# Gate projection of a delta-rule layer: 64 weight columns held stationary over 512 tokens, then turned back to token rows

## What was changed

The 64 columns of the weights become the stationary operand and 512 tokens of `hT` pass over them, so that the products lie turned (64 gate columns by 2048 tokens) in four PSUM banks. VectorE copies each bank to `z` and adds the bias, which is now one scalar per partition. Then, for each of 16 tiles of 128 tokens, three products with `z` as the stationary operand and the 64 by 64 identity as the moving one turn it back to token rows: one in the order of the tokens, two of 64 tokens for the exchanged order. The copy to `gl` and the sigmoid to `beta` read the results in four pieces of 64 partitions each instead of one of 128. The order of the weights and of the bias in DRAM follows.

```diff
-            for b in range(B):
-                for c in range(NC3):
-                    for h in range(2):
-                        tok = slice(b * S + c * CH3, b * S + (c + 1) * CH3)
-                        for to, first, count in (((h, 0, 2),) if c % 2 == 0 else ((1 - h, 0, 1), (h, 1, 1))):
-                            cols = slice(first * PAIRS3, (first + count) * PAIRS3)
-                            o = ps[64 * to:64 * to + 64, b, c * 2 * PAIRS3 + cols.start:c * 2 * PAIRS3 + cols.stop]
-                            for k in range(KC):
-                                pe.matmul(o, hT[:, k, tok], wba[:, k, h, cols], start=(k == 0), stop=False, tile_position=(0, 64 * to))
-                            last = pe.matmul(o, core.ones[0:1, 0:CH3], dtb[0:1, h, cols], start=False, stop=True, tile_position=(0, 64 * to))
+            for n in range(T // BANK):
+                for k in range(KC):
+                    last = pe.matmul(ps[0:4 * PAIRS3, n, :], wba[:, k, :], hT[:, k, n * BANK:(n + 1) * BANK], start=(k == 0), stop=(k == KC - 1))
+                last.then_inc(zp, 1)
+            turn = core.ident[0:4 * PAIRS3, 0:4 * PAIRS3]
+            for t in range(NT):
+                pe.wait_ge(zd, t // 4 + 1)
+                b, cols = t // GC3, slice(t % GC3 * 4 * PAIRS3, (t % GC3 + 1) * 4 * PAIRS3)
+                pe.matmul(ps[:, TILES[0] + b, cols], z[:, t * P:(t + 1) * P], turn, start=True, stop=True)
+                for r in range(2):
+                    tok = slice(t * P + (1 - r) * CH3, t * P + (2 - r) * CH3)
+                    last = pe.matmul(ps[rows(r), TILES[1] + b, cols], z[:, tok], turn, start=True, stop=True, tile_position=(0, 64 * r))
             last.then_inc(bap, 1)
             pe.wait_ge(gl_r, 1)
-            pe.wait_ge(beta_r, 1)
+            pe.wait_ge(beta_r, 4)
...
-            act.wait_ge(va_r, 1)
-            act.activation(by_chunk(beta), part(0), ACT.Sigmoid).then_inc(beta_r, 1)
+            act.wait_ge(bap, 1)
+            act.wait_ge(va_r, 4)
+            for r in range(2):
+                for swapped in range(2):
+                    act.activation(by_tile(beta, r, r ^ swapped), part(r, swapped, 0, swapped), ACT.Sigmoid).then_inc(beta_r, 1)
...
             c = Chain(dve, own)
+            dve.wait_ge(load, 80)
+            for n in range(T // BANK):
+                dve.wait_ge(zp, n + 1)
+                dve.tensor_scalar(z[:, n * BANK:(n + 1) * BANK], ps[0:4 * PAIRS3, n, :], dtb[:, 0:1], None, ALU.add).then_inc(zd, 1)
             dve.wait_ge(bap, 1)
-            dve.tensor_copy(by_chunk(gl), part(1)).then_inc(va_r, 1)
-            dve.wait_ge(va_r, 1)
+            for r in range(2):
+                for swapped in range(2):
+                    dve.tensor_copy(by_tile(gl, r, r ^ swapped), part(r, swapped, 1, r)).then_inc(va_r, 1)
+            dve.wait_ge(va_r, 4)
```

More of the change, by code:

```diff
@@ L2092, in gates3, with part @@
     with Phase(core, "b3") as ph:
-        wba, dtb, na = ph.sb("wba", [P, KC, 2, 2 * PAIRS3]), ph.sb("dtb", [1, 2, 2 * PAIRS3]), ph.sb("na", [P, PAIRS3])
-        load, bap, beta_r, va_r, own, mag_r, ln_r, na_r, gl_r, sums, e_r = (
-            ph.sem(n) for n in ("load", "bap", "beta", "va", "own", "mag", "ln", "na", "gl", "sums", "e"))
+        wba, dtb, na = ph.sb("wba", [P, KC, 4 * PAIRS3]), ph.sb("dtb", [4 * PAIRS3, 1]), ph.sb("na", [P, PAIRS3])
+        z = ph.sb("z", [4 * PAIRS3, T])
+        load, zp, zd, bap, beta_r, va_r, own, mag_r, ln_r, na_r, gl_r, sums, e_r = (
+            ph.sem(n) for n in ("load", "zp", "zd", "bap", "beta", "va", "own", "mag", "ln", "na", "gl", "sums", "e"))
         block = ph.block()
         flat = lambda v: v[:].rearrange("p b i c -> p (b i c)")
-        by_chunk = lambda v: v[:].rearrange("p b i c -> p b c i")
+        rows = lambda r: slice(64 * r, 64 * r + 64)
+        by_tile = lambda v, r, par: v[rows(r)].rearrange("p b i (j a) -> p a b j i", a=2)[:, par]
         of_parity = lambda v, a: v[:].rearrange("p b i (j a) -> p a (b i) j", a=2)[:, a]
         COLS = B * PAIRS3 * NC3
-        part = lambda n: ps[:, 0:B, 0:NC3 * 2 * PAIRS3].rearrange("p b (c w i) -> p b c w i", c=NC3, w=2)[:, :, :, n, :]
+        TILES = (4, 6)
+        def part(r, swapped, w, head):
+            v = ps[rows(r), TILES[swapped]:TILES[swapped] + B, 0:GC3 * 4 * PAIRS3].rearrange("p b (j h w i) -> p h w b j i", h=2, w=2, i=PAIRS3)
+            return v[:, head, w]
         @block.sync
@@ L3107, in layout_attention3 @@
     cw = g("conv_w").reshape(3, PAIRS3, P, TAPS3)[[1, 0, 2]].transpose(2, 1, 0, 3)
-    wba = g("w_ba").reshape(PAIRS3, 2, 2, H).transpose(3, 1, 2, 0).reshape(KC, P, 2, 2 * PAIRS3).transpose(1, 0, 2, 3)
-    dtb = np.zeros((1, 2, 2 * PAIRS3), np.float32)
-    dtb[0, :, PAIRS3:] = g("dt_bias").reshape(PAIRS3, 2).T
+    wba = g("w_ba").reshape(PAIRS3, 2, 2, H).transpose(3, 1, 2, 0).reshape(KC, P, 4 * PAIRS3).transpose(1, 0, 2)
+    dtb = np.zeros((2, 2, PAIRS3), np.float32)
+    dtb[:, 1] = g("dt_bias").reshape(PAIRS3, 2).T
+    dtb = dtb.reshape(4 * PAIRS3, 1)
     c = np.zeros((P, NCONST3), np.float32)
```

## The computation

```python
ba = (hidden_states @ w_ba.T).reshape(Bsz, Sl, NH, 2)     # NH = 32: 64 columns in all
b, a = (ba[..., 0], ba[..., 1])
g = -jnp.exp(A_log) * jax.nn.softplus(a + dt_bias)
beta = jax.nn.sigmoid(b)
...
def step(Sstate, xs):
    q_t, k_t, v_t, g_t, b_t = xs
    Sstate = Sstate * jnp.exp(g_t)[..., None, None]
    kv = jnp.einsum('bhk,bhkv->bhv', k_t, Sstate)
    delta = (v_t - kv) * b_t[..., None]
    Sstate = Sstate + k_t[..., :, None] * delta[..., None, :]
    ...
```

## Where the time went without the edit

| what | before |
|---|---|
| median time | 5064.07 us |
| the profiled execution: its time, its span | 5072.44 us, 5070.4 us |
| busy: PE, weight load | 4314.5 us (85%), 2627.0 us (52%) |
| busy: DVE, ACT, POOL | 2256.2 us, 1796.4 us, 1150.8 us |
| mean granted TensorE clock | 0.87 |
| gate products in `gates3`, first and last start | 2759.2 us, 2843.2 us |
| barrier's end, first DMA issue of `heads3` | 2860.5 us |

### Its profile

How to read it: one execution, slowest core, us unless ns; L and a number is a source line. 1 busy time by engine, 2 the same in 40 slices (tenths; PEclk the granted TensorE clock), 3 DMA queues, 4 the chain that set the end, 5 groups by cost and what they waited for, 6 DMA issues and landing times. The chain is left out here.

```text
span 5070.4 us, 110954 instructions
## 1 busy us (share of the span) xinstructions
PE 4314.5 (85%) x45765; PEld 2627.0 (52%) x45824; DVE 2256.2 (44%) x3826; ACT 1796.4 (35%) x2794; POOL 1150.8 (23%) x1633
## 2 busy tenths in 40 slices
PE   7789869999967858779998789899988888889879
PEld 3233744544544634446466555555555555555547
DVE  5933244334443252431322255565556555555431
ACT  2057121221220113231110245555555555555431
POOL 2000110000015241310000144444444444444300
PEclk8689679999978967889998679998999998898878
DMA  1000000000021510000100000000000000000000
GB/s 43 1 1 1 26 33 1 9 9 0 3 86 52 173 52 0 0 21 0 51 0 5 9 7 9 8 8 8 8 8 8 8 8 8 8 8 8 6 13 17
DMA packets 37871, 91.96 MB, mean 18 GB/s; under 512 B 6914, under 2 KB 27173, under 8 KB 33920
## 3 DMA queue, kind: packets, MB, share of 16 engines
q1 hardware_dynamic: 27072, 69.45, 4.0%
q0 software_dynamic: 6144, 11.62, 0.8%
q10 hardware_dynamic: 4224, 4.19, 0.3%
HBM read 69.96 MB, written 20.45 MB: 18 GB/s over the span
## 5 line engine op out<-in xcount | busy, mean ns | idle before, releaser
L2426 PE MATMUL ps<-h_normT,h_w 128*128 128x512 f32 (+1 forms) x1008 | 456.1, 560 | 62.2 <-DVE h_xx L3001 55.9
L2943 DVE SCALAR_TENSOR_TENSOR h_cv<-h_raw,h_cw,h_cv 128x1023 f32<-128x1023 f32 (+2 forms) x288 | 371.3, 1299 | 22.3 <-ACT h_cv L2776 19.6
L3062 DVE SCALAR_TENSOR_TENSOR h_st<-h_st,d_gcs,ps 128x64 f32<-128x64 f32 x448 | 125.0, 279 | 493.8 <-PE ps L2701 493.3
L2775 ACT ACTIVATE h_raw<-ps 128x512 f32<-128x512 f32 x192 | 114.8, 598 | 529.9 <-PE ps L2426 529.0
L2335 POOL TENSOR_TENSOR h_gm<-h_gm,h_tmp 128x15 f32<-128x15 f32 (+7 forms) x480 | 260.5, 543 | 37.6
L2343 POOL TENSOR_TENSOR h_sq<-h_sq,h_qsq 128x512 f32<-128x512 f32 x64 | 79.9, 1270 | 806.8 <-ACT h_sq L2922 806.8
L877 PE MATMUL ps<-a_probT,a_v 128*128 128x512 f32 x512 | 232.5, 613 | 25.1 <-DVE a_probT L939 25.1
L2426 PEld LDWEIGHTS ps<-h_normT,h_w 128*128 128x128 f32 x1008 | 172.7, 201 | 156.1 <-issue 137.0
L854 PE MATMUL ps<-a_qkT 128*128 128x512 f32 x512 | 230.0, 593 | 3.1 <-DVE a_v L930 3.1
L2701 PEld LDWEIGHTS ps<-h_st,h_mT 64*64 64x64 f32 x1792 | 93.5, 137 | 245.3 <-issue 239.7
L1922 PE MATMUL ps<-h_normT,e_wgu 128*128 128x512 f32 (+1 forms) x448 | 204.3, 600 | 5.2 <-DMA e_wd<-in_e_wd 4.0
(11 more groups left out here) (515 smaller groups left out, 9587.2 us busy)
## 6 DMA issues: line engine op xcount, KB each, us to landing
m_wgu<-in_m_wgu SPq DMA_DIRECT2D x8, 1408.0 KB
h_w<-in_d_w SPq DMA_DIRECT2D x48, 128.0 KB, 2.1
m_wd<-in_m_wd SPq DMA_DIRECT2D x8, 704.0 KB
m_rows_in<-r_zero SPq DMA_DIRECT2D x4, 1024.0 KB, 12.2
e_xe<-m_rows_in SPq DMA_DIRECT2D x8, 512.0 KB
m_rows_out<-e_y ACTq DMA_DIRECT2D x8, 512.0 KB, 11.4
e_wgu<-in_e_wgu SPq DMA_DIRECT2D x1, 3520.0 KB
a_t_raw<-in_t_w SPq DMA_DIRECT2D x4, 768.0 KB, 4.4
```

What stands on the lines that cost most here:

```text
L2426: last = pe.matmul(ps[:, PROJ[m], lo:hi], w[:, kind, k, :], hT[:, k, b * S + tb * BANK + lo:b * S + tb * BANK + hi], start=(k == 0), stop= ...
L2943: dve.scalar_tensor_tensor(out=d, in0=raw[:, kind, 0:S - back], scalar=tap(pr, kind, TAPS3 - 1 - back), in1=d, op0=ALU.mult, op1=ALU.add). ...
```

## Timing with the edit

The kernel now needs 1.2% less time.

| | before | after |
|---|---|---|
| median time, first comparison | 5065.79 us (5057.12 to 5071.15, 4 runs) | 5005.19 us (4982.47 to 5023.5, 4 runs) |
| ratio, 95% interval | | 0.9878 (0.9838 to 0.9918) |
| the profiled execution: its time, its span | 5072.44 us, 5070.4 us | 5023.5 us, 5021.7 us |
| mean granted TensorE clock of it | 0.87 | 0.873 |

What follows compares the result with a forecast made beforehand. The prediction took TensorE's old gate products, 84.4 us wholly on the path, to bound the stage. Removing them, less 26 us for the replacement and 2 us for copies in pieces, gave about 56 us off: 5008 us, range 4994 to 5022.

Steps and rivals of the forecast that it cites:

- TensorE's products bound the stage and lay wholly on the path: Gate stage: TensorE alone works from 2759 to 2843.5 us, VectorE waits and a barrier follows, so 84.4 us lie on the path.
- the old products cost 0.145 us each because they are narrow: Old gate products: 288 small products, 576 instructions at 0.145 us each, at a granted clock of 0.50; all of them go.
- the 16 wide instructions take 10 to 14 us: New gate projection: 8 products over 512 tokens, 13.7 us if the clock stays low, about 10 us if it rises halfway.
- VectorE's copies, put at under 1 us: New gate stage: four biased copies run beside the next bank; only the last shows, under 1 us.
- the turning products take 15.7 us at the low clock and 8 us at the full one: New gate stage: 48 products, 96 instructions, 64 at 0.145 us and 32 at about 0.20 us at the low clock.
- copies in four pieces cost 2 us more: End of the gate stage: copy and sigmoid in four pieces, about 1.2 us more each, in series, so 2 us more.
- The replacement: Gate stage: wide products, last visible copy and turning products in place of the old ones, 19 to 30 us, likeliest 26.
- The sum of the prediction: Whole kernel: 84.4 - 26 - 2, about 56 us off, giving 5008 us.
- the head loop would not be granted a slower clock for it: Head loop behind the stage: the clock follows what TensorE has just done, and it idles 10 us before the loop in either kernel.
- The rival: Head loop, some 1800 us: about 3.5% less clock gives back 63 us, for 5071 us; a slower result had chance 0.01.

## Afterwards

### Why the time fell as forecast, and which reason behind it was wrong

**The main cause.** The old gate products alternated, 96 times, between a stationary operand of 128 rows (tokens by channels) and one of a single row (the ones of the bias product), and TensorE lost about 0.28 us at each of the 191 changes. With the same 576 instructions sorted, so that there is one change, the gate products took 31.9 us instead of 84.4 us: 52.4 us, and 52.4/190 = 0.28 us. With the order kept and the bias product given 128 rows, 127 of them zero, they took 38.8 us, and the whole kernel 5021.33 us instead of 5067.4 us. With the bias products left out they took 21.5 us, 0.056 us an instruction instead of 0.146 us. All three ran at a granted clock of 0.50, as the old products did. What is lost at a change is of two kinds, by the start times of the records. Without changes, two sequences of products run beside each other, each with a start every 0.107 us, together one every 0.056 us; between two changes there is only one sequence. That the two are the products for PSUM partitions 0 to 63 and those for 64 to 127 is inferred from their order in the kernel. The lost overlap is a little over half of the loss, and the wait at the change itself the rest, some 0.12 us. The split is an estimate, and no run took the one without the other. The changed kernel adds the bias on VectorE, so its projection has no such change in it. That is worth 52.4 of the 62.1 us that it gains in the gate products (84.37 to 22.25 us); the new arrangement with its 112 instructions gives the other 9.7 us (31.9 to 22.25 us).

The Trainium skill, "TensorEngine Tiling (Array Packing)", section "Key Properties", says that changing the tiling mode, and not just the tile, drains TensorE. Its section "Available Configurations" lists tiles of 128 rows and tiles of 32 rows as different configurations; that a product of one row runs in the second is inferred. The three runs agree with that rule: with the changes gone, 45.5 to 52.4 us of the 84.4 us went with the same 576 instructions.

**That TensorE's products bound the stage and lay wholly on the path.** Right. VectorE waited for the last of them before and after, and 45.5 us taken from the products alone, by giving the bias product 128 rows, took 46.1 us from the median.

**That the old products cost 0.145 us each because they are narrow, so that the gain is that of having fewer.** Wrong, and the step that failed. 0.145 us was an average over a mixture, and the prediction read it as the price of one instruction. The same shape runs at 0.056 us where its neighbours have as many rows and the two halves of the partitions run beside each other. The total of 84.4 us was read from the trace and did not depend on it, so the forecast of the time survived the wrong reason. In part that was luck: the new kernel adds its bias on VectorE for another reason. A new kernel that had kept products of one row between the others would have been priced in the same way, without the cost of its changes.

**That the 16 wide instructions take 10 to 14 us.** They took 9.7 us. The clock rose among them as it did in the stage behind, from a start every 0.86 us to one every 0.43 us. Of VectorE's copies, put at under 1 us, nothing showed: the first turning product started as the last wide one ended. But the width is not what counted: with 64 tokens to a product and 128 instructions the projection took 10.1 us and the kernel 5002.74 us.

**That the turning products take 15.7 us at the low clock and 8 us at the full one.** Near: 1.02 us a tile at the low clock is 16.3 us for 16 tiles, 0.62 us at the high one is 9.9 us, and the mixture took 12.6 us. The size was right although it was built on the price above. These products alternate between stationary operands of 64x128 and 64x64. The 0.056 us is no measure for them, since 64 columns move in each: with 64 moving columns and one half of the partitions an instruction took 5.04/47 = 0.107 us at the low clock, and with 128 stationary columns about 0.20 us (the turning of the tokens ahead of the stage). Two at 0.20 us and four at 0.107 us, or at half of it where the halves overlap, would be 0.6 to 0.8 us a tile, an estimate, where 1.02 us was measured; whether the rest is the price of their changes was not tried.

**That copies in four pieces cost 2 us more.** Right: from the copy to `gl` to the end of `gates3` 19.04 us instead of 16.92 us.

**The sum.** The replacement was put at 19 to 30 us, likeliest 26 us, and took 22.25 us; this is the largest error of size. Left out were the loads ahead of the first product, 5.54 us instead of 4.32 us; but with a single edit to the old products they took 4.4 to 5.5 us too, so this may not belong to the change. The sum of the prediction was 56 us, the gate stage's own difference is 58.8 us, and the medians of two series differ by 60.6 and 63.5 us.

**That the head loop would not be granted a slower clock for it.** Right as far as the medians go, but the clock does move. The rival was 3.5% less clock and 63 us given back. Behind the stage the kernel before took 2209.9 us at a granted clock of 0.89. One profile of the changed kernel took 2231.2 us at 0.88, with TensorE busy some 27 us longer; another took 2207.3 us at 0.90. The old products sorted took 2203.7 us, and the new kernel with 64 tokens to a product 2203.5 us, both at 0.89. So a slower clock behind the stage is seen in one profile at a third of the rival's price, and not in the next of the same kernel; what sets it is open. It can be part of why the changed kernel's first four runs spread over 41 us.

The kernel without bias products shows how much the head loop can vary: 61.1 us longer behind the stage, with TensorE busy 31.8 us more at a clock of 0.87 and idle 29.3 us more, so that of the 62 us that its stage gained its one run kept about 9 us. Its idle time of the kind issue was 80.2 us over all of TensorE's groups there, against 60.8 us in the kernel before and 50.0 and 53.9 us in the changed one. It did not come with a shorter stage alone, since with the bias product padded to 128 rows, and a stage 44.4 us shorter, the two lines that stood out in that run had 0.4 us together. Where it comes from is not shown.

**Wide products ahead are no substitute.** Six of them put in front of the old ones brought the clock to 1.00 for 3.3 us of narrow products and 0.50 for the other 79 us; the kernel took 5078.07 us.

### What to carry to other kernels

An average over a stretch of mixed instructions is not the price of one of them: before a product's cost is put down to its width, its count or the clock, look at how long a run of equal products takes. A bias product of one row should not stand between products of 128 rows: do such products all behind one another where the accumulation allows it, give them the full number of rows with zeros, or add the bias on the engine that empties PSUM. When a stage ahead of a long loop is edited, read the loop as well, because in one variant here it gave back nearly all that the stage had gained. Read it whole, busy time, granted clock and all idle time: the two lines that stood out here had more idle time in the changed kernel, and the loop as a whole had less of that kind.

### What the hardware showed that was not expected

- The change between stationary operands of 128 rows and of one row cost about 0.28 us at a granted clock of 0.50, against 0.056 us for an instruction of 64 stationary and 16 or 32 moving columns in a run of its like.
- That 0.056 us is two sequences of instructions side by side, each with a start every 0.107 us; that one is for PSUM partitions 0 to 63 and one for 64 to 127 is inferred. With all output on partitions 0 to 63 and 64 moving columns the pace was 0.107 us an instruction (first row of the next fence, 47 in 5.04 us).
- TensorE was busy without a gap in the gate stage of the kernel before and was granted 0.50 of its clock for all 84 us; in the run without bias products it was so for 21.5 us. With the weights stationary and 64 tokens to a product it was granted 0.50 in the first of these two windows and 0.95 in the second:

```profile
2755.46:2760.50 5.04, 5.04 (x47) 5.04 (x48) 0.74 (x1) 0.00 (x0) 0.00 (x0) 0.50 0.00 0
2760.50:2765.60 5.10, 5.10 (x85) 5.03 (x83) 1.49 (x2) 0.00 (x0) 0.00 (x0) 0.95 0.01 3
```

  The busy share of the profile does not tell which clock an engine is granted.
- The same head loop took from 2203.5 to 2271.0 us in seven kernels and eight profiles that differ only ahead of it, at granted clocks of 0.87 to 0.90.
